# A four-layer graph network on one core: the first pass computes three output groups side by side

**Profiler page.** One profiled execution on the slowest core, in us unless ns is written; L12 is line 12 of the kernel. 1 busy time (PEld: TensorE's weight loads), 2 busy tenths in 40 slices (PEclk: granted clock), 3 DMA queues, 4 the chain that ended last, 5 costly groups with the idle time before them and its releaser, 6 DMA issues.

```text
span 1131.3 us, 14740 instructions
## 1 busy us (share of the span) xinstructions
PE 1107.9 (98%) x5056; PEld 912.8 (81%) x5056; DVE 1049.6 (93%) x1452; ACT 912.9 (81%) x1278; POOL 48.0 (4%) x40
## 2 busy tenths in 40 slices
PE   5999999999999999999999999999999999999998
PEld 4778888888888778888888888888888888788886
DVE  6899997999999999898988999999999999998987
ACT  6999987799788578788887888888778778877774
POOL 0000000000000000000000111112111121100000
PEclk9999999999999999999999999999999999999999
DMA  9999998999998899999999999999999999999992
GB/s 328 404 391 393 405 409 313 341 393 409 371 377 315 308 381 375 409 371 360 376 373 383 332 371 364 345 374 340 393 348 347 368 361 335 337 410 370 380 365 113
DMA packets 113835, 408.36 MB, mean 361 GB/s; under 512 B 12640, under 2 KB 13920, under 8 KB 113760
## 3 DMA queue, kind: packets, MB, share of 16 engines
q1 hardware_dynamic: 113760, 407.42, 95.3%
HBM read 405.27 MB, written 2.10 MB: 360 GB/s over the span
## 4 chain that ended last, share of the span: by engine, by line
PE 72%; DVE 17%; ACT 3%; issue 3%; DMA 3%; SPq 1%; ACTq 0%; DVEq 0%
PE bank L701 45%; PE bank L705 23%; DVE a_lo L485 11%; PE bank L722 3%; DMA raw<-in_adj_t_dram 2%; ACT a_hi L357 1%; DVE x_sb L580 1%; ACT a_hi L359 1%; DMA raw<-in_adj_dram 1%; DVE stats L516 1%; DVE acc L573 1%; DVE h_lo L485 1%; SPq L299 1%; DVE h_lo L509 1%; PE bank L763 0%
## 5 line engine op out<-in xcount | busy, mean ns | idle before, releaser
L485 DVE TENSOR_TENSOR a_lo<-raw,a_hi 128x1024 fp32r<-128x1024 f32 x560 | 659.2, 1218 | 40.7 <-ACT a_hi L357 21.9
L701 PE MATMUL bank<-a_hi,h_hi 128*128 128x512 f32 x1400 | 437.2, 393 | 12.1 <-DVE h_lo L509 10.3
L705 PE MATMUL bank<-a_lo,h_hi 128*128 128x512 f32 x1400 | 434.9, 392 | 5.6 <-DVE a_lo L485 4.8
L357 ACT ACTIVATE a_hi<-raw 128x1024 fp32r<-128x1024 f32 x368 | 376.9, 1055 | 71.0 <-PE bank L705 55.6
L701 PE MATMUL bank<-a_hi,h_lo 128*128 128x512 f32 x1400 | 432.0, 390 | 0.0
L705 PEld LDWEIGHTS bank<-a_lo,h_hi 128*128 128x128 f32 x1400 | 260.8, 188 | 70.0 <-DVE a_lo L485 17.1
L701 PEld LDWEIGHTS bank<-a_hi,h_hi 128*128 128x128 f32 x1400 | 259.1, 188 | 65.1 <-DVE h_lo L509 10.2
L701 PEld LDWEIGHTS bank<-a_hi,h_lo 128*128 128x128 f32 x1400 | 263.1, 188 | 55.6
L359 ACT ACTIVATE a_hi<-raw 128x1024 fp32r<-128x1024 f32 x192 | 201.8, 1054 | 27.0 <-PE bank L705 12.7
L485 DVE TENSOR_TENSOR a_lo<-acc,a_hi 128x1024 fp32r<-128x1024 f32 x144 | 170.5, 1219 | 14.3 <-ACT a_hi L357 11.6
L357 ACT ACTIVATE a_hi<-acc 128x1024 fp32r<-128x1024 f32 x144 | 148.4, 1055 | 24.9 <-PE bank L705 23.8
(11 more groups left out here) (75 smaller groups left out, 420.8 us busy)
## 6 DMA issues: line engine op xcount, KB each, us to landing
raw<-in_adj_t_dram SPq DMA_DIRECT2D x496, 512.0 KB, 6.7
acc<-in_adj_t_dram SPq DMA_DIRECT2D x144, 512.0 KB, 6.5
raw<-in_adj_dram SPq DMA_DIRECT2D x128, 512.0 KB, 7.0
out_dram<-x_sb SPq DMA_DIRECT2D x7, 256.0 KB, 6.7
x_sb<-in_x_dram SPq DMA_DIRECT2D x3, 512.0 KB, 11.8
x_sb<-in_x_dram SPq DMA_DIRECT2D x2, 256.0 KB, 4.1
out_dram<-x_sb SPq DMA_DIRECT2D x2, 128.0 KB, 1.7
w_sb<-in_L_gnn_W_dram SPq DMA_DIRECT2D x3, 64.0 KB, 10.3
```

Of the source, the lines that this page charges most:

```text
L357: act.activation(sub_hi_of(n), sub_raw(n), ACT.Copy).then_inc(sub_hi, 1)
L485: dve.tensor_tensor(sub_lo_of(n), sub_raw(n), sub_hi_of(n).bitcast(F32), ALU.subtract).then_inc(sub_lo, 1)
L701: pe.matmul(bank[half][:, :], weights, hi_a[:, half * GW:(half + 1) * GW], start=start and weights is hi_w, stop=False)
L705: last = pe.matmul(bank[half][:, :], hi_w, lo_a[:, half * GW:(half + 1) * GW], start=False, stop=stop)
```

**Starting point.**

- median of 3 runs: 1132.54 us (1132.07 to 1133.21)
- the profiled execution: time / span: 1133.05 us / 1131.3 us
- TensorE (PE) busy: 1107.9 us, 98%
- VectorE (DVE) busy: 1049.6 us, 93%
- ScalarE (ACT) busy: 912.9 us, 81%
- bytes moved by DMA: 408.36 MB, mean 361 GB/s
- granted TensorE clock: full in all 40 slices
- chain that ended last: PE 72%, DVE 17%, ACT 3%, issue 3%, DMA 3%

**Task.**

```python
h = jnp.maximum(_layernorm(x, axis=-1), 0.0)
x = x + _L0_gnn_ref(h, adj, W_in, W_out)     # A_norm @ h @ W_in + (A.T)_norm @ h @ W_out
h = jnp.maximum(_layernorm(x, axis=-1), 0.0)
x = x + _L1_gnn_ref(h, adj, W, b)            # x1 = swish(adj@h@W + b); swish(adj@x1@W + b)
h = jnp.maximum(_layernorm(x, axis=-1), 0.0)
x = x + _L2_gnn_ref(h, adj, W, b)            # relu(sym_norm(adj + I) @ h @ W + b)
h = jnp.maximum(_layernorm(x, axis=-1), 0.0)
x = x + _L3_gnn_ref(h, adj, W, b)            # relu(sym_norm(adj + I) @ (h @ W) + b)
```

**Change tried.** The first pass after the first layer takes its substeps in another order: groups 0, 1 and 2 go through feature blocks 0 to 15 one after the other, then all three through 16 to 23, then all three through 24 to 31, each with its own pair of PSUM banks, and then group 3 runs through all 32 blocks. The finishing of the pass's groups 0 to 2 (copy out, weight product, bias, silu, split) is placed in the substeps of group 3, one half group every seven substeps. The first layer's tables for its last two groups get later places, and four loads into borrowed space wait for earlier weight products than before. The other passes are as they were.

```diff
+        side_ps = (run_ps[2], run_ps[0], run_ps[1], run_ps[2])
...
+        seq1 = []
+        for k0, k1 in ((0, 2 * CB), (2 * CB, 3 * CB), (3 * CB, NB)):
+            for g in range(NG - 1):
+                seq1 += [(g, k, k == 0, k == NB - 1) for k in range(k0, k1)]
+        seq1 += [(NG - 1, k, k == 0, k == NB - 1) for k in range(NB)]
...
+        def last_of(sweep, g):
+            return S0 + seq1.index((g, NB - 1, False, True)) if sweep == 1 else n_of(sweep, g, NS - 1)
...
-        DEGREES = {step_end[b] + (9, 9, 4, 4)[b]: b for b in range(NG)}
+        DEGREES = {step_end[b] + (9, 9, 6, 8)[b]: b for b in range(NG)}
         for b in range(NG):
             for half in range(2):
-                ROW_WEIGHTS[step_end[b] + (2, 2, 2, 1)[b] + (2, 2, 1, 1)[b] * half] = (b, half)
-                ROW_ADD[step_end[b] + (11, 11, 6, 5)[b] + 2 * half] = (b, half)
-                COL_WEIGHTS[step_end[b] + (16, 16, 10, 8)[b] + (2, 2, 2, 1)[b] * half] = (b, half)
-                COL_ADD[step_end[b] + (25, 25, 13, 12)[b] + 2 * half] = (b, half)
+                ROW_WEIGHTS[step_end[b] + (2, 2, 2, 9)[b] + 2 * half] = (b, half)
+                ROW_ADD[step_end[b] + (11, 11, 7, 14)[b] + (2, 2, 2, 4)[b] * half] = (b, half)
+                COL_WEIGHTS[step_end[b] + (16, 16, 12, 20)[b] + 2 * half] = (b, half)
+                COL_ADD[step_end[b] + (25, 25, 17, 26)[b] + (2, 2, 4, 6)[b] * half] = (b, half)
         STATS = {step_end[b] + at: 2 * b + half for b, half, at in
-                 ((0, 0, 30), (0, 1, 50), (1, 0, 29), (1, 1, 38), (2, 0, 16), (2, 1, 22), (3, 0, 15), (3, 1, 19))}
+                 ((0, 0, 30), (0, 1, 50), (1, 0, 29), (1, 1, 38), (2, 0, 25), (2, 1, 35), (3, 0, 38), (3, 1, 50))}
...
         LO = {step_end[b] + at: 2 * b + half for b, half, at in
-              ((0, 0, 41), (0, 1, 61), (1, 0, 38), (1, 1, 47), (2, 0, 23), (2, 1, 29), (3, 0, 21), (3, 1, 25))}
-        DSQ = (S0 + 28, S0 + 30, S0 + 31)
+              ((0, 0, 41), (0, 1, 61), (1, 0, 38), (1, 1, 47), (2, 0, 34), (2, 1, 44), (3, 0, 47), (3, 1, 59))}
+        DSQ = (S0 + 64, S0 + 67, S0 + 70)
...
+        SLOT1 = 7
+        START1 = last_of(1, 0) + 1 - S0
...
+        def banks_of(sweep, g):
+            return side_ps[g] if sweep == 1 else out_ps[g % 2]
+
+        def done1(at, i):
+            return [q for q in range(NQ - 2) if START1 + SLOT1 * q + at == i]
...
-                    sp.wait_ge(z_ready, z_col(2, 1) + 1)
+                    sp.wait_ge(z_ready, (z_col(1, 1), z_col(1, 1), z_row(2, 1), z_col(2, 1))[raw_place[n] - RAWS] + 1)
...
+            for i in range(NG * NS):
+                hi(S0 + i)
+                first_layer(S0 + i)
+                for q in done1(AT_PROD[0], i):
+                    prod_out(1, q // 2, q % 2)
+                for q in done1(AT_SILU[1], i):
+                    silu(1, q)
+                for q in done1(AT_HI[1], i):
+                    split_hi(1, q)
...
+            for i, (g, k, first, last) in enumerate(seq1):
+                if first and g < NG - 1:
+                    pe.wait_ge(part_added, drained(len(runs) - 3 + g)[1])
+                elif first:
+                    pe.wait_ge(prod_ready, prod_of(1, 1) + 1)
+                if g == 0 and k % GB == 0:
+                    pe.wait_ge(h_ready, split_n(0, k // GB) + 1)
+                products(S0 + i, h_hi[1][:, k, :], h_lo[1][:, k, :], banks_of(1, g), first, last)
+                first_layer(S0 + i)
+                for q in done1(AT_WEIGHTS[0], i):
+                    finish(1, q // 2, q % 2)
```

More of the change, by code:

```diff
@@ L158, in n_of @@
             return S0 + ((sweep - 1) * NG + g) * NS + s
+        seq1 = []
[3 more added lines that the diff above has]
+        seq1 += [(NG - 1, k, k == 0, k == NB - 1) for k in range(NB)]
+        assert len(seq1) == NG * NS
+        def last_of(sweep, g):
+            return S0 + seq1.index((g, NB - 1, False, True)) if sweep == 1 else n_of(sweep, g, NS - 1)
         substeps = [(adj if kind else adj_t, d, k) for _, kind, d, k, _, _ in seq]
-        substeps += [(adj_t, g, k) for sweep in range(SWEEPS) for g in range(NG) for k in range(NB)]
+        substeps += [(adj_t, g, k) for g, k, _, _ in seq1]
+        substeps += [(adj_t, g, k) for sweep in range(1, SWEEPS) for g in range(NG) for k in range(NB)]
         raw_place = [n % RAWS if n < S0 else (n - S0) % RAWS1 for n in range(len(substeps))]
@@ L255, in build_gnn_stack @@
         STATS = {step_end[b] + at: 2 * b + half for b, half, at in
-                 ((0, 0, 30), (0, 1, 50), (1, 0, 29), (1, 1, 38), (2, 0, 16), (2, 1, 22), (3, 0, 15), (3, 1, 19))}
+                 ((0, 0, 30), (0, 1, 50), (1, 0, 29), (1, 1, 38), (2, 0, 25), (2, 1, 35), (3, 0, 38), (3, 1, 50))}
         STD = {step_end[b] + at: 2 * b + half for b, half, at in
-               ((0, 0, 35), (0, 1, 55), (1, 0, 33), (1, 1, 42), (2, 0, 19), (2, 1, 25), (3, 0, 17), (3, 1, 21))}
+               ((0, 0, 35), (0, 1, 55), (1, 0, 33), (1, 1, 42), (2, 0, 29), (2, 1, 39), (3, 0, 42), (3, 1, 54))}
@@ L259, in build_gnn_stack @@
         AFFINE = {step_end[b] + at: 2 * b + half for b, half, at in
-                  ((0, 0, 36), (0, 1, 56), (1, 0, 34), (1, 1, 43), (2, 0, 20), (2, 1, 26), (3, 0, 18), (3, 1, 22))}
+                  ((0, 0, 36), (0, 1, 56), (1, 0, 34), (1, 1, 43), (2, 0, 30), (2, 1, 40), (3, 0, 43), (3, 1, 55))}
         RELU = {step_end[b] + at: 2 * b + half for b, half, at in
-                ((0, 0, 40), (0, 1, 60), (1, 0, 37), (1, 1, 46), (2, 0, 22), (2, 1, 28), (3, 0, 20), (3, 1, 24))}
+                ((0, 0, 40), (0, 1, 60), (1, 0, 37), (1, 1, 46), (2, 0, 33), (2, 1, 43), (3, 0, 46), (3, 1, 58))}
@@ L404, in prod_out @@
             def prod_out(sweep, g, half):
-                act.wait_ge(sub_used, n_of(sweep, g, NS - 1) + 1)
+                act.wait_ge(sub_used, last_of(sweep, g) + 1)
                 act.wait_ge(z_ready, z_of(sweep, 2 * g + half) - 1)
-                act.activation(prod_t[:, half, :], out_ps[g % 2][half][:, :], ACT.Copy).then_inc(prod_ready, 1)
+                act.activation(prod_t[:, half, :], banks_of(sweep, g)[half][:, :], ACT.Copy).then_inc(prod_ready, 1)
             def silu(sweep, q):
@@ L441, in _ @@
                 first_layer(n)
-            for sweep in range(1, SWEEPS + 1):
+            for i in range(NG * NS):
[7 more added lines that the diff above has]
+                    split_hi(1, q)
+            for sweep in range(2, SWEEPS + 1):
                 for g in range(NG):
@@ L447, in _ @@
                         hi(n_of(sweep, g, s))
-                        if ps == 0:
-                            first_layer(n_of(sweep, g, s))
-                            continue
                         for half in halves(AT_PROD, s):
@@ L653, in _ @@
                 first_layer(n)
-            for sweep in range(1, SWEEPS + 1):
+            for i in range(NG * NS):
+                lo(S0 + i)
+                first_layer(S0 + i)
+                for q in done1(AT_Z, i):
+                    z_out(1, q)
+                for q in done1(AT_LO[1], i):
+                    split_lo(1, q)
+            for sweep in range(2, SWEEPS + 1):
                 for g in range(NG):
@@ L783, in _ @@
                     bank = out_ps[g % 2]
[L784 to L787, removed]
+                    pe.wait_ge(prod_ready, prod_of(sweep, 2 * g) - 2)
                     for s in range(NS):
```

**Effect.** The edit hardly moved the run time (-0.48%).

The kernel after takes 1126.79 us (median of 6 runs, 1125.98 to 1128.93) against 1132.30 us before (6 runs, 1131.17 to 1133.21): a ratio of 0.9952, 95% interval 0.9941 to 0.9963, or 5.5 us. The change is faster, and by more than the range allowed (it ended at 1128.3). The profiled execution took 1127.55 us with a span of 1125.8 us, 5.5 us under the span before.

The account below looks back on a forecast made before the run. TensorE was taken to bound the kernel, waiting around the first pass's start for VectorE's a_lo splits. From 1132.5 us, minus 3.9 lost there, plus 0.5 still lost, it forecast 1129.1 us, range 1128.3 to 1131.2.

Parts of the forecast that it names:

- What bounds the stretch: Around the first pass's start, TensorE waits for VectorE's a_lo splits, crowded by finishing of the first layer's last two groups.
- How much was lost: From 300 to 440 us, TensorE's matmuls are busy 136.12 of 140 us, so 3.9 us are lost.
- What the change leaves: Right after the first pass starts VectorE stays dense, so about 0.5 us is still lost.
- What the moved finishings cost: Six finishings moved into the pass's last group, seven substeps apart, fit VectorE's slack and cost nothing.
- The feared waits for ScalarE's copies: Each of six packed finishings makes TensorE wait one substep: 8.2 us, about 1136.8 us in all; chance of slower 0.06.
- The slack sum: Before the change, 28 us of VectorE finishing meets 8.3 us slack in 37 substeps, plus 7 us from weight products.

**Why the prediction was wrong.**

The mechanism was right and one size was off: how much time the kernel before lost.

**What bounds the stretch (held).** The prediction said that around the start of the first pass TensorE waits for VectorE's splits of the matrix tiles (`a_lo`), because the finishing of the first layer's last two groups of outputs is packed there. That is the main cause of the measured gain of 5.5 us: the finishing is spread over more tiles, VectorE's splits come in time, and TensorE's weight loads wait 1.4 us for them from 340 to 440 us, where they waited 7.4 us. With 24 of the 32 x_sb updates and three quarters of those groups' statistics left out, and nothing else touched, the kernel before took 1125.86 us instead of 1131.95; with the order of the new kernel but the old places of the finishing it took 1132.94 us, no gain at all. With the four loads into borrowed space held back as before, the new kernel took 1126.39 us, the full gain. ScalarE's part is small: in the kernel before, VectorE was idle for it 1.1 us in this stretch.

**How much was lost (the step that failed).** The prediction took the loss from TensorE's matmul busy time, 136.12 of 140 us, so 3.9 us, and this term of its sum was too small. The stretch really lost 6.8 us: 28 substeps (a substep is one tile, six products) and four weight products took 48.43 us, and at the pace of the undisturbed chain, 1.36 and 0.89 us each, they take 41.6. The busy time hides waits because the rows of matmuls overlap: a row lasts about 393 ns, but in a stream of them one starts every 227 ns (0.91 us for four). A wait first has to use up the tail of the row before it. The timeline of TensorE in the kernel before shows it, first the matmuls and then the weight loads (start us, us; in brackets the idle time and its releaser):

```profile
389.04 0.61 PE L701 MATMUL bank<-a_hi,h_lo 128*128 128x512 f32 x2
390.60 0.73 PE L705 MATMUL bank<-a_lo,h_hi 128*128 128x512 f32 x2 [0.94 <-DVE a_lo L485]
391.17 0.62 PE L701 MATMUL bank<-a_hi,h_hi 128*128 128x512 f32 x2
391.63 0.63 PE L701 MATMUL bank<-a_hi,h_lo 128*128 128x512 f32 x2
```

```profile
388.82 0.41 PEld L701 LDWEIGHTS bank<-a_hi,h_lo 128*128 128x128 f32 x2
390.60 0.30 PEld L705 LDWEIGHTS bank<-a_lo,h_hi 128*128 128x128 f32 x2 [1.36 <-DVE a_lo L485]
```

From 389.04 to 391.63 us three pairs of matmuls are issued in 2.59 us, which at full pace takes 1.36; 1.23 us are lost, and the matmul row owns up to 0.94. The weight loads, whose rows do not overlap in an undisturbed stream (two take 0.41 of every 0.455 us), say 1.36. From 340 to 440 us the waits read as follows, in the kernel before and then in the kernel after (us in total, times, longest):

```profile
PEld bank L705 <- DVE a_lo L485: 7.4, 9, 1.5
...
PE bank L705 <- DVE a_lo L485: 3.7, 5, 1.1
```

```profile
PEld bank L741 <- DVE a_lo L516: 1.4, 2, 1.1
PE bank L741 <- DVE a_lo L516: 0.6, 1, 0.6
```

In the kernel before, nine waits of 7.4 us stand on the load side, near the 6.8 us found by counting substeps; on the matmul side four of the nine have vanished, and half of the time. The Trainium skill, page "Perfetto Trace Analysis", section "Identifying the Most-Contended Engine", calls matmul busy share a poor measure of how close a kernel is to its roofline, since matmuls are pipelined, and recommends the busy share of the weight loads, beside the share of peak arithmetic. Its section "Tensor Engine Instruction (MATMUL, LD_WEIGHTS)" adds that the end of a matmul's row is estimated from its size. No run here shows how a row's end is made; rows of 393 ns that start every 227 ns fit it. On busy shares this trace agrees with the page: for the same 200 loads the loads' busy share went from 34.34 of 48.43 us to 34.95 of 42.81, from 71% to 82%, while the matmuls' went from 92% to 99%.

**What the change leaves (too small).** The prediction left 0.5 us lost; 1.2 us are, most of them between 400 and 410 us, where TensorE's matmul rows show 9.36 of 10 us. With the 6.8 us in place of 3.9, the same sum would have been 6.8 - 1.2 = 5.6 us saved, which is what the two profiles differ by from substep 256 to 284.

**What the moved finishings cost (held).** Six finishings of the first pass went towards its end, seven substeps apart, priced at nothing. The kernel after was 5.56 us ahead at substep 284 and at substep 384, which lies behind all of them. The feared waits for ScalarE's copies, 8.2 us, did not come.

**The slack sum, which could have shown the miss.** The prediction also reckoned 28 us of extra VectorE work in some 37 substeps against 8 us of slack and 7 us of weight products. That is 13 us too much for VectorE, far more than 3.9 us unless its lead takes the rest. The trace of the kernel before closes this sum. From the split for substep 243 to that for substep 280 VectorE took 67.9 us, 2.2 us of idle time included; TensorE needs 37 x 1.36 + 6 x 0.91 = 55.8 us for those substeps, with the six weight products that stand there. Of the 12.1 us between, VectorE gave up 6.1 us of lead (its split began 6.2 us before TensorE began substep 243 and 0.1 us before it began substep 280), and TensorE waited 6.0 us. So the work was sized about right, and a reading of the lead would have given the loss.

Such a sum cannot give the place, though. Spreading the finishing of the last group alone, which takes most of the work out of the pass's first substeps, brought only 2.1 us (1129.90 us; in the profiles 3.4 us). The finishing of the group before it still came just ahead of the pass: the tile of the pass's first substep was split at 380.85 us, when TensorE began that substep (380.84), while in the full change the split ends 3.2 us ahead.

What stays open: no kernel was run with the new places and the old order. It is only argued that the order is what makes them possible: in the old order feature block 20 would be read 20 substeps into the pass, and its features are now split 27 substeps into it. The run without most of the work left numbers out of the result, so it shows where the time goes, and not another way to save it.

**What to carry to other kernels.**

To size a stall of TensorE, take one stretch that begins and ends at the same piece of work, count its substeps, and compare its length with the undisturbed pace; or read the idle time of the weight loads. The matmul busy time gave only a lower bound here, 3.9 of 6.8 us, and hid the short waits altogether. Look also at how far the feeding engine is ahead when the stretch begins: work that stands before a stretch can use up the lead without a wait of TensorE, and the waits come later. When an engine with little slack per step carries bursts of extra work, look for what fixes the deadline of the bursts: reordering the consumer so that it needs the late results later can make room to move them. Here no instruction became faster, the moved bursts gained 5.5 us, and the reorder alone was worth nothing.

**What the runs showed that was not expected.**

- Half of a stall can be missing from the matmul rows: 3.7 us shown, 7.4 us on the weight loads, 6.8 us by the count of substeps.
- VectorE was busy 96 to 99% of the dense stretch both with 6.8 us lost (46.62 of 48.43 us) and with 1.2 us lost (42.19 of 42.81). Its busy share doesn't tell whether it holds TensorE up.
- The start of the program varied by 2 us between two executions with the same instructions: substep 240 began at 354.59 us in the kernel before and at 352.61 us in the one with less VectorE work, which up to there is the same. From substep 240 to 256 both then took 25.39 us. Spans of single profiles can't be compared more closely than those 2 us; differences between two substeps of each can.
- VectorE used up its lead ahead of the pass with no wait of TensorE there: the split for substep 243 ended 5.0 us before TensorE began that substep, the split for substep 256 just as TensorE began it (380.01 against 379.98 us), and the first long wait came five substeps later, at 390.60 us.
